# Far part left in PSUM, temporal matmul and scores by rounded and low parts, chunks regrouped

### What is the reference?

```python
# block 1: attention, keys and values are the same tensor f
q    = x + embed[stage][:, :, None]
attn = softmax(q @ f^T)
x    = x + attn @ f
# block 2
ctx      = causal_ema(x, tau_ctx)
gated    = x * sigmoid([x, ctx] @ Wg^T + bg)
h1       = gelu(x @ Wn1^T + bn1)
mod      = 0.5 + sigmoid(h1 @ Wn2^T + bn2)                # 32 values for each position
traces   = causal_ema(gated * mod[..., d], tau_raws[d])   # for each d of 32
temporal = sum_d traces[d] * softmax(blend)[d]
gate     = sigmoid(temporal @ Wtemp^T + btemp)
soma     = gelu(x @ Wsoma^T + bsoma)
out      = layernorm((soma * gate) @ Wout^T) * gamma + beta
x        = x + out
```

### Which lines change?

- The scores (of all pairs but the first) and the temporal matmul become "thrice". The rounded queries and keys (`qh`, `kTh`) are made by ScalarE, their low parts (`ql`, `kTl`) by GpSimd. `Wtemp` joins the packed weights that are split once at the start.
- `farT` is gone, with ScalarE's copies into it and GpSimd's addition. VectorE adds `acc` to the far part in PSUM (`sum_far`), ScalarE rounds the sum (`sum_high`) and VectorE takes the low part (`sum_low`); this is done in the next step.
- The chunks are regrouped (`SLOTS`), so that the far part takes four matmuls for each half of a pair, of 80, 176, 64 and 48 columns, where it took five, of 64, 64, 128, 64 and 64.
- The pieces are put in another order on all four engines.

```diff
+    SLOTS = [0] + list(range(CS - REP + 1, CS)) + list(range(1, REP + 1))
...
+            def queries_low(pair):
+                need(pool, qh_sb, pair)
+                pool.tensor_tensor(ql[:, :, :, :], qT[:, :, :, :], qh[:, :, :, :].bitcast(F32), ALU.subtract).then_inc(ql_pool, 1)
+            def keys_low_by_channel(pair):
+                need(pool, kTh_sb, pair)
+                pool.tensor_tensor(kTl[:, :, :, :], kT[:, :, :, :], kTh[:, :, :, :].bitcast(F32),
+                                   ALU.subtract).then_inc(kTl_pool, 1)
...
-                def add_far():
-                    need(pool, far_sb, (s + 1) * 2)
-                    need(pool, near_pool, s * NADD + FAR_AFTER)
-                    pool.tensor_tensor(acc[:, pr, 0:T], acc[:, pr, 0:T], farT[:, 0:T, :], ALU.add)\
-                        .then_inc(far_pool, 1)
...
+                if n:
+                    queries(s + 2)
                 add(1)
...
-                queries(s + 2)
...
-                add_far()
                 add(14)
+                add(15)
                 if n:
                     keys_low(s + 2)
-                add(15)
                 leaving()
...
+            def queries_high(pair):
+                need(act, q_pool, pair + 1)
+                act.copy(qh[:, :, :, :], qT[:, :, :, :]).then_inc(qh_sb, 1)
+            def keys_high_by_channel(pair):
+                need(act, kT_in, (pair + 1) * 16)
+                act.copy(kTh[:, :, :, :], kT[:, :, :, :]).then_inc(kTh_sb, 1)
...
+                def sum_high(k):
+                    need(act, sum_dv, (s - 1) * 2 + k + 1)
+                    act.copy(tailh[:, k, :], recP[:, k, :]).then_inc(acch_sb, 1)
...
-                def keep_far(t):
-                    act.copy(farT[:, t, :], recP[:, t, :]).then_inc(far_sb, 1)
...
                 # scores
-                            ins = pe.matmul(attP[:, b, t * S:(t + 1) * S], qT[:, k, b, t * P:(t + 1) * P],
-                                            kT[:, k, b, :], start=(k == 0), stop=(k == CT - 1))
+                            if r:
+                                ins = thrice(dst, [v[:, k, b, at] for v in (qh, ql)],
+                                             [v[:, k, b, :] for v in (kTh, kTl)], k == 0, k == CT - 1)
...
                 # turn_gated
-                    need(pe, far_sb, (s - 1) * 2 + b + 1)
+                    need(pe, accl_dv, (s - 1) * 2 + b + 1)
...
                 # temporal
-                        need(pe, near_pool, s * NADD)
-                        need(pe, far_pool, s)
+                        need(pe, accl_dv, s * 2)
...
-                        ins = pe.matmul(tailP[:, e, :], WtF[:, k, e * P:(e + 1) * P], acc[:, pa, k, :],
-                                        start=(k == 0), stop=(k == CT - 1))
+                        ins = thrice(tailP[:, e, :], blocks(Wt, k, e), (tailh[:, k, :], taill[:, k, :]),
+                                     k == 0, k == CT - 1)
...
                 # far
-                        pe.matmul(recP[:, k, at:at + HALF], Hw[:, 0, b, of], reads[0], start=True, stop=True)
-                        pe.matmul(recP[:, k, at + HALF:at + P], Hw[:, 1, b, of], reads[1], start=True, stop=True)
-                        pe.matmul(recP[:, k, at + P:at + S], Hw[:, 0, b, of], carry[:, :], start=True, stop=True)
-                        pe.matmul(recP[:, k, at + P:at + P + HALF], Hw[:, 2, b, of], reads[0],
+                        pe.matmul(recP[:, k, at:at + P - FIRST], Hw[:, 1, b, of], early[:, :], start=True, stop=True)
+                        pe.matmul(recP[:, k, at + P - FIRST:at + S], Hw[:, 0, b, of], late[:, :], start=True, stop=True)
+                        pe.matmul(recP[:, k, at + P + CH:at + S - FIRST], Hw[:, 3, b, of], early[:, CH:],
                                   start=False, stop=False, skip_group_check=True)
-                        ins = pe.matmul(recP[:, k, at + P + HALF:at + S], Hw[:, 3, b, of], reads[1],
+                        ins = pe.matmul(recP[:, k, at + S - FIRST:at + S], Hw[:, 2, b, of], late[:, 0:FIRST],
                                         start=False, stop=True, skip_group_check=True)
...
+                def sum_far(k):
+                    if r or k < CT // 2:
+                        need(dve, near_pool, s * NADD)
+                    else:
+                        dve.wait_ge(half_dv, NADD)
+                    need(dve, far_ps, (s - 1) * 2 + k + 1)
+                    dve.tensor_tensor(recP[:, k, :], recP[:, k, :], acc[:, pa, k, :], ALU.add).then_inc(sum_dv, 1)
+                def sum_low(k):
+                    need(dve, acch_sb, (s - 1) * 2 + k + 1)
+                    dve.tensor_tensor(taill[:, k, :], recP[:, k, :], tailh[:, k, :].bitcast(F32),
+                                      ALU.subtract).then_inc(accl_dv, 1)
```

More of the change, by code:

```diff
@@ L31, with build @@
 P = 128
-def build(nc, x_pos, f_pos, x_chn, f_chn, stage, embed, blend, columns, rows, wn2, wt, weights, out):
+def build(nc, x_pos, f_pos, x_chn, f_chn, stage, embed, blend, columns, rows, wn2, weights, out):
     PAIRS, _, NB, ST, D = x_pos.shape
@@ L47, in build @@
     CS = P // CH
-    assert ST == 2
+    assert ST == 2 and CS == 2 * REP
     EPS = 1e-5
@@ L63, in build @@
     NADD = CH - 1
-    FAR_AFTER = 13
     bias_d = nc.dram_tensor("bias_rows", (PAIRS, NB, S), F32, kind="Internal").ap()
@@ L87, in build @@
         Wn1 = packed(4 * CT * D, CT, P)
-        assert WC == 4 * CT * D + CT * P
-        WtF = sb("WtF", [P, CT, D])
+        Wt = packed(4 * CT * D + CT * P, CT, D)
+        assert WC == 5 * CT * D + CT * P
         cols = sb("cols", [P, columns.shape[1]])
@@ L105, in build @@
         leave = sb("leave", [P, CS, NT])
-        read = sb("read", [P, 2, REP, CH])
-        carry = sb("carry", [P, P])
+        FIRST = (REP - 1) * CH
+        late = sb("late", [P, FIRST + P])
+        early = sb("early", [P, CH + REP * CH])
+        carry = late[:, FIRST:]
         near = sb("near", [P, CH, D], F32R)
@@ L124, in build @@
         qT = xT
+        qh, kTh = sb("qh", [P, CT, NB, S], F32R), sb("kTh", [P, CT, NB, S], F32R)
+        ql, kTl = sb("ql", [P, CT, NB, S], F32R), sb("kTl", [P, CT, NB, S], F32R)
         prob = sb("prob", [P, NB, ST, S])
@@ L144, in build @@
         prod = sb("prod", [P, NPROD, CT, N])
-        h1, thM = sb("h1", [P, N]), sb("thM", [P, N])
-        farT = sb("farT", [P, CT, N])
+        h1 = thM = sb("h1", [P, N])
         acc = sb("acc", [P, 2, CT, N])
@@ L157, in build @@
         emb, biasR = gn[0:NSTAGE, 0, 0, :], gn[0:B, 0, 1, :]
-        zeros = farT[:, 0, 0:S]
+        zeros = sb("zeros", [P, S])[:, :]
         once = prod[:, :, :, :].rearrange("p i t n -> p (i t n)")
@@ L172, in build @@
         attP, recP, tailP = (ctx.enter_context(nc.psum_tensor(n, [P, 2, N], F32)) for n in ("attP", "recP", "tailP"))
-        stage_in, cols_in, blend_in, rows_in, wn2_in, w_in, wt_in = (
-            sem(n) for n in ("stage_in", "cols_in", "blend_in", "rows_in", "wn2_in", "w_in", "wt_in"))
+        stage_in, cols_in, blend_in, rows_in, wn2_in, w_in = (
+            sem(n) for n in ("stage_in", "cols_in", "blend_in", "rows_in", "wn2_in", "w_in"))
         bias_out = sem("bias_out")
@@ L197, in build @@
         q_pool = sem("q_pool")
+        qh_sb, ql_pool, kTh_sb, kTl_pool = sem("qh_sb"), sem("ql_pool"), sem("kTh_sb"), sem("kTl_pool")
         score_ps, negmax_dv, prob_sb, rowinv_dv = sem("score_ps"), sem("negmax_dv"), sem("prob_sb"), sem("rowinv_dv")
@@ L210, in build @@
         st_ps, Hw_dv = sem("st_ps"), sem("Hw_dv")
-        far_ps, far_sb, far_pool = sem("far_ps"), sem("far_sb"), sem("far_pool")
+        far_ps, sum_dv = sem("far_ps"), sem("sum_dv")
         near_ps, near_dv, near_pool = sem("near_ps"), sem("near_dv"), sem("near_pool")
-        half_dv, farhalf_dv = sem("half_dv"), sem("farhalf_dv")
+        half_dv = sem("half_dv")
+        acch_sb, accl_dv = sem("acch_sb"), sem("accl_dv")
         soma_ps, soma_sb = sem("soma_ps"), sem("soma_sb")
@@ L278, in _ @@
               .then_inc(rows_in, 16)
-            sp.dma_start(WtF[:, :, :].rearrange("p t d -> p (t d)"), wt).then_inc(wt_in, 16)
             def load_next(s):
@@ L316, in _ @@
             pool.memset(zeros, 0.0).then_inc(c_zeros, 1)
-            pool.memset(read[:, :, :, :], 0.0).then_inc(c_zeros, 1)
-            pool.memset(carry[:, :], 0.0).then_inc(c_zeros, 1)
+            pool.memset(late[:, :], 0.0).then_inc(c_zeros, 1)
+            pool.memset(early[:, :], 0.0).then_inc(c_zeros, 1)
             pool.wait_ge(c_zero, 1)
@@ L351, in add @@
                     need(pool, near_dv, s * NU + DONE[j])
-                    if j == FAR_AFTER + 1:
-                        need(pool, far_pool, s + 1)
-                    elif j > 1:
+                    if j > 1:
                         need(pool, near_pool, s * NADD + j - 1)
@@ L412, in body @@
                 add(6)
+                add(7)
                 root()
-                add(7)
                 add(8)
-                residual_beta()
```

(140 more changed lines are left out.)

5 lines of the change are left out of this document (removed).

### What does the profiler show before the change?

One profiled execution on the slowest core, in us unless ns is written; L12 is line 12 of the kernel. 1 busy time (PEld: TensorE's weight loads), 2 busy tenths in 40 slices (PEclk: granted clock), 3 DMA queues, 4 the chain that ended last, 5 costly groups with the idle time before them and its releaser, 6 DMA issues.

```text
span 699.2 us, 11978 instructions
## 1 busy us (share of the span) xinstructions
PE 652.7 (93%) x3722; PEld 548.2 (78%) x3722; DVE 516.7 (74%) x1001; ACT 323.7 (46%) x696; POOL 492.4 (70%) x349
## 2 busy tenths in 40 slices
PE   5386999999999999999999999999999999999964
PEld 3265779888887879888887879888887989888652
DVE  7767668687777768677776768677776778678963
ACT  2733273544536363544436364544537354553302
POOL 3214876968778695968878696968778696876640
PEclk9888999999999999999999999999999999999967
DMA  7303130220303120130313121030212121000000
GB/s 258 103 3 103 31 107 31 76 92 30 135 30 105 60 102 33 55 110 30 122 43 105 60 87 48 34 131 30 108 57 105 60 74 63 30 1 31 1 31 30
DMA packets 14638, 48.00 MB, mean 69 GB/s; under 512 B 1906, under 2 KB 2072, under 8 KB 14488
## 3 DMA queue, kind: packets, MB, share of 16 engines
q1 hardware_dynamic: 14616, 47.73, 19.3%
HBM read 39.30 MB, written 8.42 MB: 68 GB/s over the span
## 4 chain that ended last, share of the span: by engine, by line
PE 87%; DVE 6%; issue 3%; ACT 2%; POOL 0%; DMA 0%; POOLq 0%; DVEq 0%; SPq 0%
PE nearP L676 12%; PE tailP L651 8%; PE tailP L650 8%; PE tailP L649 8%; PE recP L794 8%; PE tailP L766 7%; PE attP L697 7%; PE attP L721 5%; PE attP L649 3%; PE attP L651 3%; PE attP L650 3%; PE recP L845 3%; PE recP L848 2%; PE recP L844 2%; PE attP L857 2%
## 5 line engine op out<-in xcount | busy, mean ns | idle before, releaser
L360 POOL TENSOR_TENSOR acc<-acc,prod 128x384 f32<-128x384 f32 (+14 forms) x240 | 287.8, 1199 | 89.3 <-DVE prod L1044 77.7
L1044 DVE TENSOR_TENSOR prod<-nearP,gT 128x384 f32<-128x384 f32 (+9 forms) x352 | 175.2, 517 | 95.0 <-PE nearP L676 93.7
L676 PE MATMUL nearP<-ms,near 128*128 128x256 f32 (+4 forms) x512 | 149.8, 369 | 9.6 <-DVE acc L1044 6.0
L676 PEld LDWEIGHTS nearP<-ms,near 128*128 128x128 f32 x512 | 87.1, 192 | 21.4 <-issue 7.6
L649 PE MATMUL tailP<-x2h,WH 128*128 128x512 f32 x192 | 82.8, 431 | 0.0
L651 PE MATMUL tailP<-x2l,WH 128*128 128x512 f32 x192 | 76.8, 400 | 0.0
L650 PE MATMUL tailP<-x2h,WL 128*128 128x512 f32 x192 | 76.6, 399 | 0.0
L697 PE MATMUL attP<-kT,xT 128*128 128x256 f32 x256 | 63.0, 392 | 3.2 <-POOL xT L331 3.2
L766 PE MATMUL tailP<-acc,WtF 128*128 128x512 f32 x128 | 63.0, 617 | 2.9 <-POOL acc L360 2.9
L794 PE MATMUL recP<-gn,lv 128*128 128x256 f32 x256 | 63.4, 380 | 0.6 <-ACT gn L476 0.6
L697 PEld LDWEIGHTS attP<-kT,xT 128*128 128x128 f32 x256 | 49.3, 197 | 10.7 <-issue 3.9
(11 more groups left out here) (139 smaller groups left out, 1593.5 us busy)
## 6 DMA issues: line engine op xcount, KB each, us to landing
xT<-in_x_chn SPq DMA_DIRECT2D x16, 512.0 KB, 4.3
kT<-in_f_chn SPq DMA_DIRECT2D x16, 512.0 KB, 6.2
kn<-in_f_pos SPq DMA_DIRECT2D x16, 512.0 KB, 3.3
xn<-in_x_pos SPq DMA_DIRECT2D x16, 512.0 KB, 3.3
out<-y SPq DMA_DIRECT2D x16, 512.0 KB, 2.7
bias<-bias_rows SPq DMA_DIRECT2D x15, 256.0 KB, 5.4
prod<-in_weights SPq DMA_DIRECT2D x1, 1152.0 KB, 7.7
gamma_beta<-in_rows SPq DMA_DIRECT2D x1, 256.0 KB, 7.6
```

Of the source, the lines that this page charges most:

```text
L360: pool.tensor_tensor(d, d, src, ALU.add).then_inc(near_pool, 1)
L676: ins = pe.matmul(p[:, at:at + CHN * k], near[:, j, t * P:(t + 1) * P], ms[:, pr, :].rearrange("p (c k) -> p c k", k=CH)[:, :, 0:k], start ...
L1044: dve.tensor_tensor(dst, src, gv, ALU.mult).then_inc(near_dv, 1)
```

### What were the times without the change?

| | |
|---|---|
| time, median of 3 runs | 705.21 us (701.56, 705.21, 705.66) |
| profiled execution: its own time, and its span | 701.01 us, 699.2 us |
| busy over the span: PE, DVE, ACT, POOL | 652.7, 516.7, 323.7, 492.4 us |
| granted TensorE clock, as a share of full speed, mean of the span | 0.975 |
| chain of work that ended last, PE's share | 87% |
| one step (302.09 to 341.65 us): length | 39.56 us |
| busy in that step: PE, DVE, ACT, POOL; granted clock | 39.56, 29.75, 19.56, 31.02 us; 1.00 |
| one DVE operation on 128x512 float32, PSUM among its operands | 0.68 to 0.69 us |
| one ACT copy of 128x512 from PSUM; of 128x1024 in SBUF | 0.60 us; 1.05 us |
| one POOL subtraction of 128x1024; the addition of `farT` | 2.40 us; 2.36 us |

### Did it help?

Change in run time: -2.6%.

The changed kernel takes 686.57 us (median of 4 runs, 683.81 to 687.16) against 705.43 us of the kernel before in 4 runs: a ratio of 0.9736, 95% interval 0.9699 to 0.9773. Faster by 2.6%, and 0.6 us from the forecast.

A forecast was written before the change was run, and what follows sets the result against it. TensorE was taken to bound the kernel. Savings of 1.5 us a step, 24 us in 16 steps, less 6 us of new waits and 1 us allowed at the end, led to a stated 686 us, from 677 to 699.

The forecast's parts named there:

- TensorE bounds the step, and its list is what counts: Middle step: TensorE is busy all of 39.56 us, so the length of its list and any waits at new hand-overs count.
- Temporal matmul: TensorE's two temporal pieces a step: six rounded matmuls take 1.40 us against 1.72 plain, saving 0.64 us a step.
- Scores: TensorE's two score pieces a step: twelve rounded matmuls take about 1.40 us against 1.54 for four plain, saving 0.28.
- Far part: TensorE's far pieces: eight matmuls take about 1.85 us where ten took 2.15, saving 0.6 us a step.
- New waits: TensorE held up at the new hand-overs: 0.4 us a step allowed, 6 us in all.
- the chain sum_far, sum_high, sum_low: Must end before the gated input's transposes and the temporal matmul, behind both scores and both exps; no size of its own.
- Its lead stays enough: GpSimd gains 4.8 us, loses 2.36, about 33.5 in all; queries wait for the load but late additions come earlier.
- The sum, the count of steps and the end: Whole kernel: 1.5 us a step saved over 16 steps, 24 us, against 6 us of waits and 1 us at the end.

### Why was the prediction right?

The change made the kernel faster (686.57 us against 705.43, ratio 0.9736) because TensorE, which sets the length of a step, got 1.83 us less to do in each step; two new waits gave 0.80 of it back, and the rest of the new order some 0.1. The step fell by 0.95, from 39.56 to 38.61 us. With TensorE's three savings undone together and all else kept, the kernel took 702.47 us, ratio 0.9998 to the kernel before.

- **TensorE bounds the step, and its list is what counts.** Right. Its busy time filled 14 steps before (553.82 of 553.82 us), and with its savings undone the gain was gone. After the change it is no longer its list alone: 7.7 us of the 14 steps are idle, at the two waits.
- **Temporal matmul, 0.64 us a step.** Right: six rounded products take 1.40 us, two plain ones 1.72. Undone alone it cost 0.61 us a step (693.50 us, ratio 0.9886).
- **Scores, forecast 0.28 us a step.** The size was wrong, and the net agrees by luck. The prediction priced a plain piece by the distance to the next start, 1.54 us, which leaves out its end: two plain pieces cost 3.47 us with the 0.20 by which they delay the matmul behind them, and rounded ones 2.88, so TensorE saved 0.59. (A rounded piece takes 1.44 us and not the forecast 1.40, as matmuls of 256 columns start 0.12 us apart.) Of the 0.59, 0.31 were lost at the wait ahead of the temporal matmul: with the scores plain and their helpers gone that wait was gone too, and the step was only 0.28 us longer (686.60 us, ratio 0.9792).
- **Far part, 0.6 us a step.** Right: eight matmuls 1.85 us, ten 2.15, twice a step. This rests on the traces; it was not undone by itself.
- **New waits, allowed 0.4 us a step.** They were 0.80. The prediction feared the chain sum_far, sum_high, sum_low ahead of the temporal matmul, and 0.31 us are there: ScalarE's soma gelu, which the temporal matmul needs, comes behind the 1.07 us of sum_high. That sum_high is what makes it late is read from the order of ScalarE's list; no run moved it. The other 0.49 are at the first gate sums, where the prediction saw none.
- **"Its lead stays enough", said of GpSimd.** This step failed. Before, GpSimd followed VectorE: its additions waited 77.7 us for products in the whole kernel, and 24.6 after. With the queries moved to the front of its list and the bias they need still in flight (68.5 us of waiting for it in 15 steps) it starts each step late, runs seven additions without a break, and makes the layernorm's root late; TensorE waits for the rows made with that root at the gate sums. ScalarE's variance, which the root needs and which the change put behind the hidden gelu, comes just as late. So neither remedy alone helped: with the variance back ahead of the hidden gelu the ratio was 0.9712 and the step 38.57 us, with the keys by position loaded last (so that GpSimd waits 45.4 us for the bias in place of 68.5) 0.9746 and 38.59, against 0.9736 and 38.61. Both together took 677.83 us, ratio 0.9660, with a step of 38.12. Less work on GpSimd did not remove this wait either (4.8 us a step less with the scores' helpers gone).
- **The sum, the count of steps and the end.** The prediction took 1.5 - 0.4 us 16 times and 1 us more at the end, 17 us in all, which from 705.21 us gives 688; the stated 686 lies 2 us lower without a reason. It was 0.95 us in 14 whole steps, 13.3, plus 0.7 ahead of them and 3.3 behind. The saving of a step was forecast 0.3 us too small and the waits 0.4 too small, and the end was 4.3 us better than forecast; that the time fell 0.6 us from the forecast is luck, as these misses cancel. With all three savings of TensorE undone the end was still 62.2 us, where it was 64.8 before and 61.6 after: so most of the gain at the end comes with the rest of the change, the new order and the new way of making the sum. Which of the two was not tested.

On three rounded products against one plain matmul, the Trainium skill (FP8 and Floating Point Precision, TensorE Precision Notes) says that true float32 is four passes through the array, high and low parts of both sides crossed. Leaving out low times low, as "thrice" does, would then leave three quarters; this is an estimate from that count. The traces here show 1.40 of 1.72 us at 512 columns and 2.88 of 3.47 at 256, so 0.81 and 0.83: the saving is there at both widths, and smaller than the estimate.

### What carries over to other kernels?

Where one engine is busy for the whole step, count what its pieces cost by the distance from start to start, piece by piece, and look at the piece behind as well: here the end of a plain float32 piece showed only in the matmul that followed it, and a saving of 0.59 us a step was read as 0.20. The reordering and the work moved to engines with slack were worth nothing by themselves here; the gain hung on the shorter list. When the list gets shorter, what used to hide behind it becomes a wait, so look for the chains that are next. When work goes to an engine that "has slack", ask when in the step it has it, and which small operation stands behind the new work in its list: a root of 128x4 values held TensorE up here. And when relieving one of two suspects changes nothing, look at what ends the wait now: two chains that end together must both be shortened before any time comes back.

### What was not expected of the hardware?

At 1.00 granted clock the instructions of plain float32 matmuls of 256 columns start 0.22 us apart, two to a matmul, but the last of a group only 0.03 us ahead of a rounded matmul behind it, which then takes 0.43 us to the next start in place of 0.23. With that counted, three rounded matmuls of 256 columns (2.88 / 8 = 0.36 us) save 17% against one plain one (3.47 / 8 = 0.43 us), and at 512 columns 19% (0.70 against 0.86 us). A plain float32 matmul of 64 columns still took about 0.17 to 0.22 us from start to start, and one of 80 columns 0.18 to 0.25, so for the far part the number of matmuls counted more than their columns: from ten to eight of them, with 736 columns where there were 768, it fell from 2.15 to 1.85 us.
